# Attention on two 64-row halves of TensorE's array: a stacked fp16 copy with key halves on the partition halves, and row pairs for scores and rough scores

## What was changed

The keys lie otherwise. `HALF_KEYS` is 1536 tokens, twelve key tiles. Partitions 0 to 63 of `xs` hold the first 1536 keys, partitions 64 to 127 the second 1536; columns 0 to 1535 are their high halves, columns 1536 to 3071 their low halves. The last 64 keys stay stacked as before. Rows 63 and 127 of the high part are set to ones by DMAs, and the negated maximum goes to rows 63 and 127 of `vl`.

- A slot's two key tiles are now `s` and `s + 12`, one per partition half. Each of them takes four matmuls over 64 rows: high keys with `vh` and `vl`, low keys with `vh` and `vl`. They alternate between row half 0 and row half 64 and write different banks.
- Rough scores use the high halves of the keys alone, 384 of them at a time (`KEYS`), on one row half; the last 64 keys are a second small matmul on the bank of one of the eight parts. An image has 25 x 8 = 200 of them, spread as 32 in the first step and 28 in each other, issued in twos in fixed places of the slots: two places in an even slot, one in an odd slot.
- The projection of a chunk is single precision, from the 64 rows of its image to two column halves, for all images. The split projection matrix and its preparation go.
- TensorE's and VectorE's steps are written out (`plain_steps`) instead of looped.

The diff, cut to its core:

```diff
+        HALF_KEYS = (NT - 1) // 2 * TT
+        KEYS = HALF_KEYS // 4
+        PARTS = 8
+        MAXIMA = NT * PARTS
+        SPREAD = 16 * 9
+        BLOCK_AT, INVERT_AT = 5, 13
         def tiles(s):
-            return range(2 * s, min(NT, 2 * s + 2))
+            return (s, s + (NT - 1) // 2) if s < SL - 1 else (NT - 1,)
+        def rough_range(b, q):
+            if b == B:
+                return range(0)
+            first = QT * PARTS
+            per = (MAXIMA - first) // (NCH - 1)
+            return range(first + per * (q - 1) if q else 0, first + per * q)
+        def rough_places(b, q):
+            at = [(s, p) for s in range(SL) for p in ((0, 2) if s % 2 == 0 else (0,))]
+            count = len(rough_range(b, q))
+            return {place: range(j, j + 2) for place, j in zip(at, range(0, count, 2))}
+        def rough_columns(e):
+            return KEYS + LAST if e % PARTS == PARTS - 2 else KEYS
+        def turn_at(q):
+            return 10 if q else 11
...
                 def stack(t):
+                    sp.wait_ge(ones_set, 1)
+                    sp.wait_ge(turned, (t + 1) * NG)
+                    for i in range(2):
+                        for row in (C - 1, 2 * C - 1):
+                            sp.dma_start(xs[row:row + 1, 2 * t + i, 0:HALF_KEYS],
+                                         ones_row[0:1, :]).then_inc(spread[2 * t + i], 16)
+                        sp.dma_start(xs[C - 1:C, 2 * t + i, 2 * HALF_KEYS:PIX],
+                                     ones_row[0:1, 0:LAST]).then_inc(spread[2 * t + i], 16)
                     sp.wait_ge(split, NG + t)
-                        part = slice(64 * i, 64 * i + 64)
-                        sp.dma_start(xs[0:64, 2 * t + i, :], hi[t][part, :]).then_inc(spread[2 * t + i], 16)
-                        sp.dma_start(xs[64:128, 2 * t + i, :], lo[t][part, :]).then_inc(spread[2 * t + i], 16)
+                        for half in range(2):
+                            keys = slice(half * HALF_KEYS, (half + 1) * HALF_KEYS)
+                            sp.dma_start(xs[64 * half:64 * half + C - 1, b, 0:HALF_KEYS],
+                                         hi[t][64 * i:64 * i + C - 1, keys]).then_inc(spread[b], 16)
+                            sp.dma_start(xs[64 * half:64 * half + 64, b, HALF_KEYS:2 * HALF_KEYS],
+                                         lo[t][64 * i:64 * i + 64, keys]).then_inc(spread[b], 16)
+                        sp.dma_start(xs[0:C - 1, b, tail], hi[t][64 * i:64 * i + C - 1, tail]).then_inc(spread[b], 16)
+                        sp.dma_start(xs[64:128, b, tail], lo[t][64 * i:64 * i + 64, tail]).then_inc(spread[b], 16)
                 def maxima(b, q):
-                    sp.dma_start(vh[127:128, b, at:at + whole * TT].rearrange("p (a t) -> p a t", t=TT),
-                                 mrow[0:whole, :]).then_inc(top_in, 16)
+                    for row in (C - 1, 2 * C - 1):
+                        sp.dma_start(vl[row:row + 1, b, at:at + whole * TT].rearrange("p (a t) -> p a t", t=TT),
+                                     mrow[0:whole, :]).then_inc(top_in, 16)
...
                 def project(b, k, bank):
-                    for h in range(2):
-                        ins = pe.matmul(bank, proj16[:, h, :, :].rearrange("p d c -> p (d c)"), xs[:, b, columns_of(k)],
-                                        start=(h == 0), stop=(h == 1))
+                    image = slice(64 * (b % 2), 64 * (b % 2) + 64)
+                    for copy in range(2):
+                        ins = pe.matmul(bank[64 * copy:64 * copy + 64, :], proj[image, :], xhat[image, b // 2, columns_of(k)],
+                                        start=True, stop=True, tile_position=(64 * (b % 2), 64 * copy))
+                def rough_scores(b, q, i, j):
+                    e = rough_range(b, q)[j]
+                    a, part = divmod(e, PARTS)
+                    kb, half = divmod(part, 2)
+                    if j >= RB:
+                        pe.wait_ge(rough_max, b * MAXIMA + e - RB + 1)
...
+                    rows = slice(64 * half, 64 * half + 64)
+                    queries = vh[rows, b, a * TT:a * TT + w]
+                    ins = pe.matmul(ps_m[0:w, j % RB, 0:KEYS], queries, xs[rows, b, kb * KEYS:(kb + 1) * KEYS],
+                                    start=True, stop=True, tile_position=(64 * half, 0))
+                    if part == PARTS - 2:
+                        ins = pe.matmul(ps_m[0:w, j % RB, KEYS:KEYS + LAST], queries, xs[rows, b, 2 * HALF_KEYS:PIX],
+                                        start=True, stop=True, tile_position=(64 * half, 0))
+                    ins.then_inc(rough_done, 1)
+                def scores(m, k, n, par, s, part):
...
+                        for h, half in enumerate((vh, vl)):
+                            for a in range(2):
+                                rows = slice(64 * a, 64 * a + 64)
+                                at = part * HALF_KEYS + s * TT
+                                ins = pe.matmul(bank[:, a, :], xs[rows, m, at:at + TT], half[rows, m, columns_of(k)],
+                                                start=(part + h == 0), stop=(part + h == 2), tile_position=(64 * a, 0))
...
+                        rough((s, 0))
+                        for part in range(2):
+                            if attend:
+                                if s == 0 and part == 0:
+                                    pe.wait_ge(top_in, 32 * (i + b))
+                                scores(m, k, i - 1, 1 - par, s, part)
+                            rough((s, part + 1))
...
-                steps(v, body)
+                plain_steps(body)
```

More of the change, by code:

```diff
@@ L775, in steps @@
[L775 to L776 removed]
+                    body(b, pair * 2 + 2, pair * 2 + 2 + b * NCH, b % 2)
+                    body(b, pair * 2 + 3, pair * 2 + 3 + b * NCH, (b + 1) % 2)
+                body(b, NCH - 1, (b + 1) * NCH - 1, b % 2)
+            body(B, 0, B * NCH, B % 2)
         def query_tiles(b, par):
             return QT if (b + par) % 2 == 0 else QT - 1
[L782 to L784 removed]
@@ L953, in rough_scores @@
+                    ins.then_inc(v_done, 1)
+                def rough_scores(b, q, i, j):
[4 more added lines that the diff above has]
+                        pe.wait_ge(rough_max, b * MAXIMA + e - RB + 1)
+                    elif j == TURN_BANK and i > 0:
                         pe.wait_ge(top_half, i)
-                    elif e == PROJECT_BANK and not begin and before(b, q, 1)[0] in range(B - 1):
+                    elif j == PROJECT_BANK and i > 0 and before(b, q, 1)[0] < B - 1:
@@ L955, in rough_scores @@
                         pe.wait_ge(vl_done, i + NCH)
-                    start = q * CH + (a * TT + (0 if query_tiles(b, par) == QT else C))
-                    w = query_rows(q, a)
-                    queries = slice(start, start + w) if isinstance(q, int) else bass.ds(start, w)
-                    pe.matmul(ps_m[0:w, e % RB, 0:CH], vh[:, b, queries], xs[:, b, kb * CH:(kb + 1) * CH],
-                              start=True, stop=True).then_inc(rough_done, 1)
-                def scores(m, k, n, par, s, a):
-                    if a == 0 and s < SL - 1 and not (isinstance(n, int) and n == 0 and s < 2):
-                        pe.wait_ge(exp_done, n * SL + s - 1)
-                    t = tiles(s)[a]
-                    w = tile_tokens(t)
-                    for h, half in enumerate((vh, vl)):
-                        ins = pe.matmul(ps_s[0:w, (s + par) % 2, a, 0:CH], xs[:, m, t * TT:t * TT + w],
-                                        half[:, m, columns_of(k)], start=(h == 0), stop=(h == 1))
-                    if a == len(tiles(s)) - 1:
+                    w = query_rows(a)
@@ new lines, in rough_scores @@
+                    ins.then_inc(rough_done, 1)
+                def scores(m, k, n, par, s, part):
+                    if part == 0 and s < SL - 1 and not (n == 0 and s < 2):
+                        pe.wait_ge(exp_done, n * SL + s - 1)
+                    bank = ps_s[:, (s + par) % 2, :, 0:CH]
+                    if s == SL - 1:
+                        half = vl if part else vh
+                        ins = pe.matmul(bank[0:LAST, 0, :], xs[:, m, 2 * HALF_KEYS:PIX], half[:, m, columns_of(k)],
+                                        start=(part == 0), stop=(part == 1))
+                    else:
+                        for h, half in enumerate((vh, vl)):
[4 more added lines that the diff above has]
+                                                start=(part + h == 0), stop=(part + h == 2), tile_position=(64 * a, 0))
+                    if part == 1:
@@ L1025, in body @@
                                     sums(m, i - 1, back, a)
-                        elif attend and s == 1 and step != (0, 1):
+                        elif attend and s == 1 and i > 1:
                             for back in range(SL - LAG, SL):
@@ L1029, in body @@
                                     sums(late, i - 2, back, a)
```

(17 more changed lines are left out.)

166 lines of the change are left out of this document (68 added, 98 removed).

## The computation

```
a = x . wa ; b = x . wb ; c = (x * wc) x^T
scores = a[:, :, None] + b[:, None, :] + c
attn = softmax(scores, axis=2) @ x
z, r, f = tanh / sigmoid / sigmoid of [x, attn] @ w^T + bias
return r * x + f * z
```

## The kernel as it stood

| | |
|---|---|
| runs | 1990.76, 1991.70, 1991.96 us |
| the profiled execution | 1991.12 us, of which the profile's span is 1989.3 us; the rest lies around it |
| the attention stage's steps | about 700 to 1444 us |
| TensorE (PE) busy | 1736.8 us |
| VectorE (DVE) busy | 1226.9 us |
| ScalarE (ACT) busy | 1160.3 us |
| GpSimd (POOL) busy | 668.1 us |

### Its profile

The page is one execution under the profiler, slowest core; times in us unless marked ns, Lnnn a source line. Parts: engine busy times, 40 slices in busy tenths (PEclk is TensorE's granted clock), DMA queues, the critical chain, the costliest instruction groups (busy, mean ns, idle before and its releaser), DMA issues. The chain is left out here.

```text
span 1989.3 us, 31678 instructions
## 1 busy us (share of the span) xinstructions
PE 1736.8 (87%) x11589; PEld 613.7 (31%) x11589; DVE 1226.9 (62%) x1740; ACT 1160.3 (58%) x1568; POOL 668.1 (34%) x391
## 2 busy tenths in 40 slices
PE   4468778778765699999999999999987999999998
PEld 1011111111101433333333333333334334433333
DVE  3249999999986865555565556556355345463343
ACT  3799999999822544444444444444454556566564
POOL 0798988988650400000000000000020113332222
PEclk9799999999987899999999999999986999999999
DMA  2220211210131210000000000100021000010000
GB/s 96 84 104 38 83 50 36 80 68 29 69 130 61 55 40 15 10 14 13 15 15 15 11 14 12 47 15 14 15 83 33 7 5 8 6 42 8 7 10 9
DMA packets 25804, 72.93 MB, mean 37 GB/s; under 512 B 5584, under 2 KB 14800, under 8 KB 24272
## 3 DMA queue, kind: packets, MB, share of 16 engines
q1 hardware_dynamic: 25536, 70.28, 11.1%
q10 hardware_dynamic: 144, 0.96, 0.1%
HBM read 47.84 MB, written 13.62 MB: 31 GB/s over the span
## 5 line engine op out<-in xcount | busy, mean ns | idle before, releaser
L1088 ACT ACTIVATE at_prob<-at_ps_s 128x896 f32<-128x896 f32 x336 | 305.9, 917 | 405.3 <-PE at_ps_s L970 404.8
L1257 DVE TENSOR_REDUCE at_mpart<-at_ps_m 128x1 f32<-128x448 f32 (+1 forms) x700 | 399.7, 619 | 192.7 <-PE at_ps_m L959 192.3
L424 DVE TENSOR_TENSOR cm_prod<-cm_ps_ev,win 128x1792 f32<-128x1792 f32 x196 | 388.8, 2018 | 18.3 <-ACT cm_ps_ev L475 9.5
L368 POOL TENSOR_TENSOR cm_diff<-front 128x1792 f32<-128x1792 f32 x98 | 320.4, 3273 | 65.2 <-POOLq L113 37.6
L1776 ACT ACTIVATE ge_hid<-ge_ps,ffn 128x448 f32<-128x448 f32 x448 | 249.4, 633 | 122.9 <-PE ge_ps L1643 122.9
L986 PE MATMUL at_ps_a<-at_prob,win 128*64 128x448 f32 x1344 | 296.4, 554 | 10.2 <-DVE attn L1239 10.2
L581 PE MATMUL cm_ps_acc<-cm_prod,cst 128*32 128x504 f32 x1568 | 221.3, 637 | 75.8 <-DVE cm_prod L424 45.5
L970 PE MATMUL at_ps_s<-vh,front 128*128 (+3 forms) x700 | 247.9, 354 | 1.6 <-DMA vh<-at_mrow 1.6
L970 PE MATMUL at_ps_s<-vl,front 128*128 (+3 forms) x700 | 247.3, 353 | 0.0
L959 PE MATMUL at_ps_m<-front,vh 128*128 128x448 f16 (+1 forms) x700 | 239.1, 356 | 7.7 <-DVE at_mpart L1257 6.9
L895 POOL TENSOR_TENSOR attn<-attn 64x448 f32<-64x448 f32 x28 | 31.6, 1129 | 525.0 <-DMA attn<-attn 525.0
(11 more groups left out here) (220 smaller groups left out, 1774.1 us busy)
## 6 DMA issues: line engine op xcount, KB each, us to landing
win<-x_dram SPq DMA_DIRECT2D x28, 868.0 KB
at_rden<-rden_dram SPq DMA_DIRECT2D x28, 224.0 KB, 3.2
x_dram<-win SPq DMA_DIRECT2D x4, 962.0 KB
conv_out<-cm_cout SPq DMA_DIRECT2D x28, 112.0 KB
win<-x SPq DMA_DIRECT2D x2, 1568.0 KB, 13.5
t_dram<-front SPq DMA_DIRECT2D x2, 1568.0 KB, 6.8
front<-attn SPq DMA_DIRECT2D x8, 392.0 KB, 6.2
attn<-attn SPq DMA_DIRECT2D x28, 112.0 KB, 2.2
```

Source lines behind the costliest of these rows:

```text
L368: pool.tensor_tensor(diff[:, s % ND, 0:n, :].rearrange("p n (r c) -> p n r c", c=W), a.rearrange("p n (r c) -> p n r c", c=W), b, ALU.subt ...
L424: v.tensor_tensor(prod[:, hs, :, 0:CH].rearrange("p s (r c) -> p s r c", c=W), ev.rearrange("p s (r c) -> p s r c", c=W), wv, ALU.mult).th ...
L1088: act.activation(prob_of(s)[0:w, 0:a, :], ps_s[0:w, (s + 1 - par) % 2, 0:a, 0:CH], ACT.Exp).then_inc(exp_done, 1)
L1257: v.tensor_reduce(mpart[0:w, a, kb:kb + 1], ps_m[0:w, e % RB, 0:CH], AX.X, ALU.max).then_inc(rough_max, 1)
```

## Expected

TensorE was taken to bound the attention stage: 24.8 us own work plus 0.75 stalls make a 25.55 us step, 1.07 less, 30 us over 28 steps; 1991.1 - 30 + 1 at the start = 1962 us, range 1945 to 1988.

## Timing with the edit

The edit saved 1.1% of the run time.

The changed kernel takes **1970.6 us** (median of four runs, 1970.3 to 1971.5) against 1991.8 (1990.8 to 1992.0) before: ratio 0.9893, 95% interval 0.9881 to 0.9906. It is faster by 21.2 us where 29.7 was forecast. The profiled execution took 1970.36 us.

What follows compares the result with a forecast made beforehand.

Steps and rivals of the forecast that it cites:

- the overlap: Score and rough pairs on two row halves stream together, 0.189 us a score pair; with short stalls, chance 0.73.
- the rivals with loads in turn: Weight loads of a pair go one after the other; at 0.098 us each, 0.8 us a step lost, 1985 us, chance 0.08.
- the slower 2019: Rival: 64-row weight loads in turn at 0.11 us each, a pair takes 0.22, kernel at 2019 us; chance 0.07.
- the one without overlap: Rival: row halves do not run side by side, 11.3 us more a step, about 2270 us; chance 0.02.
- the burst's 0.25 us: Going to column halves and back around each of seven single-precision bursts a step, about 0.25 us per burst.
- the rider: Small rough matmul for the last 64 keys delays its pair's partner by up to 0.16 us, 0.55 a step.
- The stalls: TensorE waits in a step for VectorE's late reductions, in even slots and at the block copy: 0.75 us together.
- The sign named for them: In the profile after, TensorE would wait for rough maxima some 10 to 20 us where it was 0.9.
- +1 us at the start: Before image 0's first rough score, 3.5 us of transfer issues add 1 us, once, with 0 and 4 as ends.
- the six big transfers: Six big transfers of image 0's stacked copy, not two, must be issued before it starts; 0.6 to 1.9 us each.
- Long stalls (1983): Case within full overlap: waits for reductions twice as long as priced, kernel at 1983 us; chance 0.08.
- the bound: Rival: VectorE becomes the limit in the steps; with 15 of 25.5 us queued, a local stall at most, 1983 us.

Runs made afterwards that it cites:

- experiment 1: Changed kernel with both members of every score pair on row half 0, so the second tile's scores are of other keys: 2220.7 us.
- experiment 8: Changed kernel with VectorE reducing 192 of 384 rough columns and without the small rough matmul for the last 64 keys: 1936.1 us.
- experiment 5: Changed kernel with VectorE's rough reductions reading 192 of 384 columns: 1939.3 us.
- experiment 7: Changed kernel with the 14 rough pairs in other places of the slots, from each image's second step on: 1959.5 us.
- Experiment 3: Changed kernel with image 0 projected over all 128 rows and columns, by a weight matrix whose lower rows are zero: 1966.7 us.
- kernels 9: Changed kernel with image 0's first-step rough matmuls three a slot, its projection over 128 rows and columns, and other places for later rough pairs: 1946.8 us.
- 10: Changed kernel with first-step rough matmuls three a slot, image 0's 128x128 projection, no product of the low halves, and its own rough-pair placing: 1934.6 us.
- kernel 4: Changed kernel with image 0's first-step rough matmuls three a slot and image 0 projected in one 128x128 matmul a chunk: 1959.2 us.
- experiments 2: Changed kernel with image 0's first-step rough matmuls placed three a slot instead of two and four: 1965.9 us.
- kernels 6: Changed kernel without the product of the two low halves of keys and queries, three pairs a slot instead of four: 1949.4 us.

## Afterwards

### Why the prediction was right or wrong

**Right: the overlap, and with it the sign.** The step that took full overlap from the convolution's pieces holds: pairs 0.19 apart, two loads in 0.10 us, and 8.13 us a step lost without it (experiment 1). That refutes the rivals with loads in turn (1985 and the slower 2019) and the one without overlap. The Trainium skill ("TensorEngine Tiling (Array Packing)", section "Key Properties") says that different tiles can load weights and multiply in parallel; by that rule the slower rival falls, and the traces agree: 0.10 us for two loads. The rule of the same section of the Trainium skill, that a change of mode drains the array, had the burst's 0.25 us behind it; the changed kernel pays the same around a burst, and around the projection as was forecast: from 1018.68 + 0.19 to the next burst's start at 1019.87 it is 1.00 us, 0.95 having been priced:

```profile
1018.68 0.35 PE L1029 MATMUL at_ps_s<-vl,front 64*128 64x448 f16 x2
1018.97 0.97 PE L989 MATMUL at_ps_m<-win,at_proj 64*64 64x448 f32 x4
1019.87 0.97 PE L1045 MATMUL at_ps_a<-at_prob,win 128*64 128x448 f32 x4
```

**Right within 0.3 us, by two errors that partly cancel: the step.** 25.55 was forecast, 25.27 is measured. TensorE's own work was put at 24.8; with the rider taken out (0.55) it should be 24.25, and experiment 8, which has neither rider nor late maxima, takes 24.27. So the other terms were right in sum. The rider was put at 0.55 and costs 0.08: "in order, the partner can't start before that rider" is wrong, it started 0.09 us or more before it (experiment 8). The stalls were put at 0.75 (0.3 to 0.4 in even slots, 0.4 at the block copy) and cost 0.92 (experiment 5). The two errors leave 0.3. The cause of the stalls was right: reductions that come late for the banks. Their place, around the block copy, fits the timeline at 1000 us and what other places gave (experiment 7). The sign named for them was a poor one: "TensorE waiting for rough maxima some 10 to 20 us" was just met, with 10.5 us over the stage and 7.7 in the 27 steps, while their cause was worth 25 us there, because such a row counts only what no other matmul covers.

**Wrong: "+1 us at the start".** This is the step that failed. It measured 13.2 us, and 2.3 more in the first attending step. What it feared, the six big transfers, did not show, because the longer projection hid them: with the short one the first rough matmul waited for them in kernels 3, 9 and 10, 1.0 to 1.1 us where the wait for ScalarE's `vh` had been 0.7 (in kernel 4 it is `vh` still). The first rough matmul did start 2.3 us later (672.5, past the 672 that was named as the mark of a miss), but behind the projection. Left out were two things in a step whose placing had not been looked at. First, image 0's projection now streams from one row half only, at a granted clock of 0.50, and the clock is still 0.50 after it; before, it was 1.00 from 670 to 690 us. Second, the rough matmuls stand two and four to a slot in TensorE's order while VectorE's list takes them in groups of three among the normalisation's work, and so each engine in turn waits for the other. Each was undone alone and recovered a part, 6.4 and 4.1 us, both together all but 0.9 to 1.6 us of the 13.2 (experiments 2, 3 and 4, and kernels 9 and 10). That the gaps of the second keep the clock down, and the slow matmuls of the first lengthen the gaps, is how I read it and is not shown; what it takes for the clock to rise was not isolated.

In the first attending step VectorE's 3.48 us operation stands ahead of the reductions, and a rough matmul waits 2.14 us for it:

```profile
721.59 3.48 DVE L1240 SCALAR_TENSOR_TENSOR attn<-win,tok,attn 128x3136 f16<-128x3136 f32 x1
...
725.65 0.33 PE L1007 MATMUL at_ps_m<-front,vh 64*128 64x384 f16 x1 [2.14 <-DVE at_mpart L1292]
```

Before, the longest such wait was 0.9. That this wait makes the 2.3 us is read from the timeline and was not tried alone. With halved reductions the step takes 24.3 us (experiment 5), which speaks for it. The clock has a part in it too: the changed kernel's step begins with 6.2 us at 0.72 (713.8 to 720 us), where before 700 to 710 us had 0.95. With the start put right that step is longer still, 728.2 - 700.9 = 27.3 in experiment 4; the same wait of 2.14 us stands in it, and the clock reads 0.78 for the first 5.1 us and 0.79 for the 8 from 712 to 720. Time at the lower clock, weighted so, is 2.8 us there and 1.7 in the changed kernel: by this estimate the clock is about the whole of the 0.9 us between the two. What let it fall stays open.

**The sum,** redone with what was measured: 27 steps x (26.62 - 25.27) = 36.4; less 13.2 and 2.3, 20.9. The forecast of 1962 missed by 8.6 us: 6.4 better in the steps (36.4 for 30), 14.5 worse ahead of them (15.5 for 1), the rest being rounding and the profiled execution's distance from the median. The range (1945 to 1988) held, though not for the case in it that had been thought of. Long stalls (1983) did not come; VectorE is not the bound either, but kernels 6 and 10 show it close behind: of 2.27 us less on TensorE a step 0.5 to 0.7 shows.

### What to carry to other kernels

A change of the rhythm in which one engine feeds another is to be costed in the odd steps first: a first step that was ordered for the old rhythm can lose more than many ordinary ones gain, and here it lost 15 of 36 us. Where two tiles of the array run side by side, an idle time in the trace is a lower bound of a wait, and the wait is measured by taking its cause away (0.3 us a step by the list, 0.92 by experiment). When a resource gets short, moving the same work to other places is worth trying before any operation is removed: it gave 0.50 of the 0.92 us.

### What was not expected of the hardware

A TensorE that is busy all the time can stay at the lower clock for long. In experiment 1, where every score matmul of a slot uses the same row half, TensorE was busy all of 40 us at 0.50, and rose to 1.00 at about 766 us, within a burst of sums; ahead of it stood eight twos of scores and the transpose of the maxima. Four bursts of the same form between 723 and 758 us had not raised it:

```profile
720.00:740.00 20.00, 20.00 (x62) 6.82 (x61) 9.57 (x13) 3.67 (x4) 0.00 (x0) 0.50 0.13 34
740.00:760.00 20.00, 20.00 (x59) 6.61 (x58) 5.36 (x11) 3.67 (x4) 0.00 (x0) 0.50 0.19 46
760.00:780.00 20.00, 20.00 (x92) 7.30 (x91) 6.69 (x14) 6.67 (x8) 0.11 (x1) 0.84 0.03 7
```

The projection of image 0 shows a difference that repeats. In all seven profiles where it runs as 28 instructions on 64 x 64 pieces (the changed kernel, 1, 2, 5, 6, 7 and 8) it takes 10.72 us, and the granted clock is 0.50 from its start to 680 us. In all five where it runs as 14 instructions over 128 rows and columns (before, 3, 4, 9 and 10) the clock is 1.00 before it ends, and it takes 7.0 to 8.4 us. Experiment 3 changes nothing else, so the form of the projection decides it; whether rows, columns or the number of instructions count was not isolated. Once the clock was at 1.00 the same half-array matmuls kept it there (0.19 us a two at 1003 us in the changed kernel, 0.38 in experiment 1). And a matmul of 64 columns that only one row half has is nearly free, 0.08 us a step for 3.6 of them (experiment 8); a longer one was not tried.
